# Two transformer layers: the second layer's up and down products out of halves, with the smaller work on VectorE and GpSimd put elsewhere

**Profiler page.** The page is one execution under the profiler, slowest core; times in us unless marked ns, Lnnn a source line. Parts: engine busy times, 40 slices in busy tenths (PEclk is TensorE's granted clock), DMA queues, the critical chain, the costliest instruction groups (busy, mean ns, idle before and its releaser), DMA issues.

```text
span 929.4 us, 16907 instructions
## 1 busy us (share of the span) xinstructions
PE 835.3 (90%) x6288; PEld 651.4 (70%) x6288; DVE 581.3 (63%) x1360; ACT 459.8 (49%) x1238; POOL 143.6 (15%) x153
## 2 busy tenths in 40 slices
PE   5746789999999887979989999999999999999997
PEld 1334557777677765757877788788787877887775
DVE  4775686867868564766664666566665675664710
ACT  2335456445463354445443745647457447465421
POOL 1221222223221120001000101011111010110111
PEclk9768799999999999889999999999999999999999
DMA  8240000000000000000011001001000010010000
GB/s 302 92 187 1 13 1 2 18 18 2 19 1 18 19 1 18 1 1 19 1 46 48 22 2 35 1 1 35 1 27 9 2 35 1 1 35 1 17 19 34
DMA packets 12543, 25.70 MB, mean 28 GB/s; under 512 B 2040, under 2 KB 7184, under 8 KB 11952
## 3 DMA queue, kind: packets, MB, share of 16 engines
q1 hardware_dynamic: 12464, 24.63, 7.7%
HBM read 22.46 MB, written 2.16 MB: 26 GB/s over the span
## 4 chain that ended last, share of the span: by engine, by line
PE 72%; DVE 16%; issue 5%; ACT 5%; SPq 1%; DMA 1%; POOL 0%; DVEq 0%; POOLq 0%; ACTq 0%
PE T L484 10%; PE T L341 9%; PE V L446 6%; PE T L364 6%; PE R L467 6%; PE T L353 6%; PE R L501 6%; PE T L383 5%; DVE nm L1082 4%; PE T L320 3%; PE T L492 2%; PE T L394 2%; PE R L432 2%; ACT pt L843 2%; PE R L484 2%
## 5 line engine op out<-in xcount | busy, mean ns | idle before, releaser
L853 ACT ACTIVATE pt<-T,negb 128x256 f32<-128x256 f32 x256 | 117.8, 475 | 57.2 <-DVE negb L1091 57.1
L484 PE MATMUL T<-h,ffn 128*128 128x256 f32 x576 | 134.3, 385 | 2.2 <-ACT pt L853 1.8
L1113 DVE TENSOR_TENSOR qk<-T,qk 128x512 fp32r<-128x512 f32 x64 | 44.3, 691 | 128.0 <-ACT qk L819 128.0
L484 PEld LDWEIGHTS T<-h,ffn 128*128 128x128 f32 x576 | 108.2, 192 | 18.4 <-issue 3.1
L341 PE MATMUL T<-hx,w_high 128*128 128x256 f32 x512 | 107.3, 293 | 4.1 <-issue 2.2
L1082 DVE TENSOR_REDUCE nm<-T 128x2 f32<-128x512 f32 x128 | 79.2, 680 | 46.0 <-PE T L394 45.8
L865 ACT COPY osb<-V 128x256 f32<-128x256 f32 x64 | 23.9, 373 | 160.8 <-PE V L446 160.4
L843 ACT ACTIVATE pt<-T 128x512 f32<-128x512 f32 x128 | 66.1, 603 | 66.8 <-PE T L417 66.8
L1100 DVE TENSOR_SCALAR pt<-pt,rinv 128x256 f32<-128x256 f32 x256 | 94.6, 432 | 2.2
L1088 DVE TENSOR_REDUCE negm<-T 128x2 f32<-128x512 f32 x128 | 82.0, 681 | 16.5 <-PE T L353 16.5
L341 PEld LDWEIGHTS T<-hx,w_high 128*128 128x128 f32 x512 | 83.7, 190 | 4.6 <-issue 4.4
(11 more groups left out here) (145 smaller groups left out, 1439.3 us busy)
## 6 DMA issues: line engine op xcount, KB each, us to landing
g<-gates SPq DMA_DIRECT2D x24, 256.0 KB, 3.4
w_raw<-in_W_qkv SPq DMA_DIRECT2D x1, 3072.0 KB, 10.0
X<-in_x SPq DMA_DIRECT2D x8, 256.0 KB, 10.3
ffn<-in_W SPq DMA_DIRECT2D x2, 1024.0 KB, 6.2
out<-X SPq DMA_DIRECT2D x8, 256.0 KB, 2.5
w_raw<-in_adaT SPq DMA_DIRECT2D x2, 768.0 KB, 5.5
w_raw<-in_W_mod SPq DMA_DIRECT2D x2, 768.0 KB, 8.4
wo<-in_W_out SPq DMA_DIRECT2D x1, 1024.0 KB, 12.1
```

The costliest lines, as they stand in the source:

```text
L484: ins = mm(bank[:, j * NTOK:(j + 1) * NTOK], ws[:, k, c:c + P], h2[:, k, :], start=(k == 0), stop=(k == FT - 1))
L853: ins = a.activation(weight(n, 2 * u + hh)[:, c], bank[:, c], ACT.Exp, bias=negb[:, u % 2, hh, t:t + 1], scale=SCALE[1], accum_out=rsum[:, ...
```

**Starting point.**

- time, median of 3 runs: 930.23 us (929.85 to 930.46)
- the profiled execution: 931.21 us, span 929.4 us
- PE busy: 835.3 us (90%), 6288 instructions
- DVE busy: 581.3 us (63%)
- ACT busy: 459.8 us (49%)
- POOL busy: 143.6 us (15%)
- chain that ended last: PE 72%, DVE 16%, issue 5%, ACT 5%
- mean granted TensorE clock: 0.962 of full speed
- one sum of a 128x512 tile into X on POOL (L693): 1268 ns

**Reference program.**

```python
mod = silu(c) @ W_mod + b_mod
sh_msa, sc_msa, g_msa, sh_mlp, sc_mlp, g_mlp = split(mod, 6)
h = layernorm(x) * (1 + sc_msa) + sh_msa
q, k, v = split(h @ W_qkv)                    # 16 heads of 64
a = softmax(q k^T / 8)
x = x + g_msa * ((a v) @ W_out + b_out)
h2 = layernorm(x) * (1 + sc_mlp) + sh_mlp
x = x + g_mlp * (gelu(h2 @ W1 + b1) @ W2 + b2)   # W1 256x1024, W2 1024x256
```

**Change tried.** In the second layer the up and down products run as three products of halves. For that, ScalarE casts W1 and W2 to their high halves and VectorE subtracts for the low ones, once, in eight pieces of 512 columns spread over six steps; W1 now lands in the place of the first layer's values, and its load no longer waits for the first layer's last hidden product. VectorE casts and subtracts the second norm's output (halve_tokens2, step 6); it casts the gelu's output in four pieces (steps 1 and 2), and GpSimd subtracts those. The subtraction for the first tokens (low_tokens) goes from GpSimd to VectorE. The cast of queries and keys of unit 3 goes from ScalarE to VectorE. VectorE's second norm, first norm and gate of the down product go to the place before the subtraction of a step's queries and keys. In second-layer steps GpSimd first waits for the maxima of the step; gated_bias goes from step 1 to 0, the power of the second norm from step 4 to 5. Many tiles are laid over others that are no longer used.

```diff
+            def hidden_second(n, i):
...
                 for j in range(2):
-                    c = (tile + j) * P
+                    c = (2 * i + j) * P
                     for k in range(FT):
-                        ins = mm(bank[:, j * NTOK:(j + 1) * NTOK], ws[:, k, c:c + P], h2[:, k, :], start=(k == 0), stop=(k == FT - 1))
+                        for e, (w, x) in enumerate([(w1_high, 0), (w1_low, 0), (w1_high, 1)]):
+                            ins = mm(bank[:, j * NTOK:(j + 1) * NTOK], w[:, k, c:c + P], h2x[:, x, k, :], start=(k + e == 0), stop=(k + e == FT + 1))
...
             def down_second(n, t):
...
                 for k in range(HID[1]):
-                    ins = mm(R[:, t * D:(t + 1) * D], hact[:, k, t * P:(t + 1) * P], w2[1][:, k, :], start=(k == 0), stop=(k == HID[1] - 1))
+                    for e, (x, w) in enumerate([(hact_high, w2_high), (hact_low, w2_high), (hact_high, w2_low)]):
+                        ins = mm(R[:, t * D:(t + 1) * D], x[:, k, t * P:(t + 1) * P], w[:, k, :], start=(k + e == 0), stop=(k + e == HID[1] + 1))
...
+piece1_at = {(NB, 6): [0], (NB, 7): [1], (NB + 1, 0): [2], (NB + 1, 1): [3]}
+piece2_at = {(NB + 2, 1): [0, 1], (NB + 2, 2): [2, 3]}
...
-            def low_tokens(n):
...
+            def after_maxima(n, u):
+                pool.wait_ge(bias_ok.sem, bias_ok.at(n, u + 1))
+            def low_hidden(n, i):
+                pool.wait_ge(ah_ok.sem, ah_ok.at(n, i + 1))
+                g.tensor_tensor(hact_low[:, 2 * i:2 * i + 2, :], hact[:, 2 * i:2 * i + 2, :], hact_high[:, 2 * i:2 * i + 2, :].bitcast(F32), ALU.subtract).then_inc(al_ok.sem, 1)
...
+                    if n >= NB:
+                        for m, w in unit_at(n, u + 2):
+                            after_maxima(m, w)
...
+            def high_up(i):    # ScalarE; high_down(i) alike
+                act.wait_ge(ffn_in[1], 16)
+                a.copy(piece1(w1_high, i), piece1(w1[1], i)).then_inc(wh1_ok, 1)
+            def low_up(i):     # low_down(i) alike
+                dve.wait_ge(wh1_ok, i + 1)
+                v.tensor_tensor(piece1(w1_low, i), piece1(w1[1], i), piece1(w1_high, i).bitcast(F32), ALU.subtract).then_inc(wl1_ok, 1)
...
+            def halve_tokens2(n):
+                dve.wait_ge(h2_ok.sem, h2_ok.at(n, 2))
+                v.tensor_copy(h2x[:, 0, :, :], h2[:, :, :]).then_inc(h2h_ok.sem, 1)
+                dve.wait_ge(h2h_ok.sem, h2h_ok.at(n, 1))
+                v.tensor_tensor(h2x[:, 1, :, :], h2[:, :, :], h2x[:, 0, :, :].bitcast(F32), ALU.subtract).then_inc(h2l_ok.sem, 1)
+            def high_hidden(n, i):
+                dve.wait_ge(a_ok.sem, a_ok.at(n, i + 1))
+                v.tensor_copy(hact_high[:, 2 * i:2 * i + 2, :], hact[:, 2 * i:2 * i + 2, :]).then_inc(ah_ok.sem, 1)
...
             def unit_heads(n, u):
+                if u == DVE_CAST:
+                    bank = filled(dve, "q1", n, u)
+                    v.tensor_copy(high.rearrange("p q c -> p (q c)"), bank[:, :]).then_inc(qka.sem, 1)
...
-                    if u == 5:
-                        for m in second(b):
-                            norm2(m)
                     for m, w in unit_at(n, u + 1):
                         for m in second(m):
                             normalise_weights(m, w)
+                    if u == 6:
+                        for m in second(b):
+                            halve_tokens2(m)
                     for m, w in unit_at(n, u + 2):
                         for m in second(m):
                             unit_maxima(m, w)
                     for m in second(n):
                         keep_turned(m, u)
+                    if u == 5:
+                        for m in second(d):
+                            gate_down(m)
+                        for m in second(b):
+                            norm2(m)
+                    if u == 2:
+                        for m in second(e):
+                            norm1(m)
+                    if u in (1, 2):
+                        for m in second(d):
+                            high_hidden(m, 2 * u - 2)
+                            high_hidden(m, 2 * u - 1)
                     for m, w in unit_at(n, u + 3):
                         for m in second(m):
                             unit_heads(m, w)
```

More of the change, by code:

```diff
@@ L32 @@
 RING = 12
+DVE_CAST = 3
 class Count:
@@ L99, in build @@
         wo = [sb("wo0", [P, KO[0], D]), sb("wo1", [P, KO[1], D])]
[L100 to L103, removed]
         X = sb("X", [P, NB, TT, D])
         pt = sb("pt", [P, RING, 512])
-        qk_odd = sb("qk_odd", [P, 4, 3, NTOK], F32R)
         osb = sb("osb", [P, RING, NTOK])
@@ L112, in build @@
         vf = area[:, :].rearrange("p (s t c) -> p s t c", s=2, t=TT)
-        vz = sb("vz", [P, 2, TT, HEADS, 32])
-        hact = sb("hact", [P, 8, NTOK])
         h = sb("h", [P, 2, FT, NTOK])
@@ L126, in build @@
         ident = sb("ident", [P, P])
-        sel0 = sb("sel0", [P, 4, P], F32R)
         negm, negb = sb("negm", [P, 2, TT]), sb("negb", [P, 2, 2, TT])
         rsum, rinv1 = sb("rsum", [P, 2, 2, TT]), sb("rinv1", [P, 2, 2, TT])
-        nm = sb("nm", [P, 2, TT, P])
-        nmT = sb("nmT", [P, 2, NTOK], F32R)
-        vt, vd, rinv = sb("vt", [P, 512]), sb("vd", [P, NTOK]), sb("rinv", [P, 16])
         mhalf = sb("mhalf", [P, TT])
@@ L140, in build @@
         wqk = sb("wqk", [P, 2, 16])
-        w_raw, w_first, cs, sq, qfull, m2, hss, hr, hn, qk_even = era(
+        w_raw, w_first, cs, sq, qfull, m2, hss, hr, hn, qk_even, vd, rinv, _, ffn, hact, qk_odd, vz, sel0, nm, nmT, vt = era(
             ("w_raw", [P, FT, 3072], F32), ("w_first", [P, FT, 768], F32), ("cs", [P, NB * TT, 2, 2, 16], F32), ("sq", [P, TT, 512], F32),
             ("qfull", [P, TT, HEADS, 16], F32), ("m2", [P, 2, HEADS, 12], F32),
-            ("hss", [P, TT, 32], F32), ("hr", [P, TT, 32], F32), ("hn", [P, TT, 32], F32), ("qk_even", [P, 4, 3, NTOK], F32R))
-        w_low, w_high, hx = era(("w_low", [P, FT, 3072], F32R), ("w_high", [P, FT, 3072], F32R), ("hx", [P, 2, 2, FT, NTOK], F32R))
+            ("hss", [P, TT, 32], F32), ("hr", [P, TT, 32], F32), ("hn", [P, TT, 32], F32), ("qk_even", [P, 4, 3, NTOK], F32R), ("vd", [P, NTOK], F32), ("rinv", [P, 16], F32), ("unused", [P, 176], F32),
+            ("ffn", [P, 18 * 256], F32), ("hact", [P, 8, NTOK], F32), ("qk_odd", [P, 4, 3, NTOK], F32R), ("vz", [P, 2, TT, HEADS, 32], F32),
+            ("sel0", [P, 4, P], F32R), ("nm", [P, 2, TT, P], F32), ("nmT", [P, 2, NTOK], F32R), ("vt", [P, 512], F32))
+        w_low, w_high, hx, w2_high, w2_low, _, hact_low, w1_high, h2x, w1_low, hact_high = era(
+            ("w_low", [P, FT, 3072], F32R), ("w_high", [P, FT, 3072], F32R), ("hx", [P, 2, 2, FT, NTOK], F32R),
+            ("w2_high", [P, 8, D], F32R), ("w2_low", [P, 8, D], F32R), ("unused2", [P, 512], F32), ("hact_low", [P, 8, NTOK], F32R),
+            ("w1_high", [P, FT, 1024], F32R), ("h2x", [P, 2, FT, NTOK], F32R), ("w1_low", [P, FT, 1024], F32R), ("hact_high", [P, 8, NTOK], F32R))
+        w1 = [ffn[:, 0:1536].rearrange("p (k n) -> p k n", k=FT), vz.rearrange("p s t h c -> p (s t h c)").rearrange("p (k n) -> p k n", k=FT)]
+        w3 = ffn[:, 1536:3072].rearrange("p (k n) -> p k n", k=FT)
+        w2 = [ffn[:, 3072:4608].rearrange("p (k n) -> p k n", k=HID[0]), ffn[:, 2048:4096].rearrange("p (k n) -> p k n", k=HID[1])]
         wqkv = [w_first, w_raw]
@@ L190, in build @@
         av_full, o_ok = count("av_full", 2, 8), count("o_ok", 0, 8)
+        wh1_ok, wl1_ok, wh2_ok, wl2_ok = sem("wh1_ok"), sem("wl1_ok"), sem("wh2_ok"), sem("wl2_ok")
+        h2h_ok, h2l_ok, ah_ok, al_ok = count("h2h_ok", 0, 1), count("h2l_ok", 0, 1), count("ah_ok", 0, 4), count("al_ok", 0, 4)
         wh_ok, wl_ok, hh_ok, hl_ok = sem("wh_ok"), sem("wl_ok"), count("hh_ok", 0, 1), count("hl_ok", 0, 1)
@@ L264, in piece, with piece1, piece2 @@
             return w[:, at[1], 2048 + 512 * at[0]:2560 + 512 * at[0]]
+        def piece1(w, i):
+            return w[:, i // 2, 512 * (i % 2):512 * (i % 2) + 512]
+        def piece2(w, i):
+            return w[:, 2 * i:2 * i + 2, :].rearrange("p k n -> p (k n)")
+        piece1_at = {(NB, 6): [0], (NB, 7): [1], (NB + 1, 0): [2], (NB + 1, 1): [3]}
+        piece2_at = {(NB + 2, 1): [0, 1], (NB + 2, 2): [2, 3]}
         def unit_tiles(u):
@@ L471, in hidden @@
             def hidden(n, i):
-                L = n // NB
-                pe.wait_ge(ffn_in[L], 16 * (3 - 2 * L))
+                pe.wait_ge(ffn_in[0], 16 * 3)
                 pe.wait_ge(h2_ok.sem, h2_ok.at(n, 2))
-                if n >= NB and i == 0:
+                bank, full = claim(pe, "hid", n, i)
+                for j in range(2):
+                    c = (2 * (i // 2) + j) * P
+                    for k in range(FT):
+                        ins = mm(bank[:, j * NTOK:(j + 1) * NTOK], (w1[0], w3)[i % 2][:, k, c:c + P], h2[:, k, :], start=(k == 0), stop=(k == FT - 1))
+                ins.then_inc(full, 1)
+            def hidden_second(n, i):
```

(84 more changed lines are left out.)

**Forecast.** TensorE was taken to bound the second layer: products save 13 to 18 us over eight passes, halving weights and the end cost 2 us each, GpSimd returns about 1 us a pass in places; forecast 916 us, between 909 and 926.

**Outcome.** The edit saved 1.3% of the run time.

The kernel with the change takes 917.12 us (915.49 to 919.96) against 929.69 us for the kernel before on the same chip: a ratio of 0.9865, 95% interval 0.9851 to 0.9879. The prediction said 916 us.

What follows compares the result with a forecast made beforehand.

Steps and rivals of the forecast that it cites:

- TensorE sets the time, and the products save 13 to 18 us: Second layer: TensorE is the busy engine; 32 up and down products a pass lose 1.6 to 2.3 us, eight passes 13 to 18.
- What is added, some 4 us a pass on VectorE, fits in: Second-layer passes: VectorE's added casts and subtractions, some 4 us a pass, fit; bare loop 6.34 us against TensorE's unit of 7.5.
- GpSimd no longer beside the weights' scaling gives back about 1 us a pass in places: Second-layer passes: moving GpSimd's work away from the scaling of the weights returns about 1 us a pass in places.
- Halving W1 and W2 costs perhaps 2 us in the turnover from the first layer to the second: Turnover between layers: halving both weights once, eight pieces on ScalarE and VectorE, costs perhaps 2 us.
- The end costs 2 us more: End of the kernel, where nothing else runs: waiting for the casts and GpSimd's last subtractions adds 2 us.
- The strongest way to the other side: VectorE-ScalarE loop, fullest units: the added 4 us a pass make TensorE wait, kernel 938 us; slower was given 0.08.

**Why the prediction was right.**

**The main cause.** A steady pass of the second layer (one sequence, from its first scores to those of the next) went from 63.57 to 60.06 us, because three products of halves take 0.36 us where a full (plain f32) product takes 0.43, and because work of VectorE and GpSimd was rearranged so that TensorE never waits in a steady pass. Neither does it alone: with all of the change but full products the pass took 62.29 us; with the products of halves, but the rearranged work back in its old places (all but the subtraction of the first tokens), it took 63.40 us, and the kernel 936.9 us, slower than before. The end, from the last scores on, where the last pass runs by itself, became 10.2 us longer, so that 12.6 us of 930 were gained and not over 20.

**TensorE sets the time, and the products save 13 to 18 us.** Right. The traces show 0.57 us less for eight products, 2.3 us less for the 32 of a pass; with full products put back the pass was 2.23 us longer, which over eight passes is 18 us, the upper end. The Trainium skill, "FP8 and Floating Point Precision", section "TensorE Precision Notes", states that true FP32 takes four passes through the PE array. The trace comes near: 0.431 us against 0.120 us is a factor of 3.6, and three products of halves save a sixth of the full one's time, not a quarter.

**What is added, some 4 us a pass on VectorE, fits in, since the loop from one of its subtractions to the next takes 6.34 us with nothing else in it, against 7.5 us of TensorE.** Right for the kernel as changed: TensorE has no wait in four steady passes. What was added takes 4.0 us a pass there, as forecast, yet VectorE is busy for 164.5 us in four passes where it was for 163.8: its scalings of the weights and of the maxima took 57.7 us before and 42.8 us after, 3.7 us a pass less, with GpSimd's additions no longer beside them. But the margin lies in the bare steps. With the work back in its old places the loop of one step was 9.65 us long, from subtraction to subtraction: the halves of the tokens and the statistics, 2.3 us, then GpSimd's power and the second norm, 1.5 us, all between the subtraction and the scaling of the weights. In the changed kernel the gate of the down product and the norm stand in the pause of some 1.9 us in which VectorE waits for ScalarE's cast anyway, and 0.64 us of the wait are left; VectorE's timeline after:

```profile
618.84 0.72 DVE L1103 TENSOR_SCALAR xn<-X,aggr,rstd 128x256 f32<-128x256 f32 x2
620.21 0.69 DVE L1166 TENSOR_TENSOR qk<-T,qk 128x512 fp32r<-128x512 f32 x1 [0.64 <-ACT qk L856]
```

**GpSimd no longer beside the weights' scaling gives back about 1 us a pass in places.** Right. With only GpSimd's work put back into its old places the pass was 0.7 to 0.9 us longer. Before, four scalings took 2.23 us beside an addition of GpSimd and 1.14 us without. The Trainium skill, "GPSIMD Engine Reference", section "1. Specifications", states that GpSimd shares its SBUF interfaces with VectorE, with contention for VectorE's instructions in a two-port mode or with two SBUF inputs. The traces agree that there is contention, for scalings and casts that read SBUF (a cast of 0.43 us took 1.22 us); in which mode these ran no run here shows.

**Halving W1 and W2 costs perhaps 2 us in the turnover from the first layer to the second.** Not seen, and too small to be seen in the whole: the time up to pass 11 fell by 4.4 us in the profiled executions, but kernels that are alike up to there differ in it by up to 5.6 us (556.4 to 562.0). Pass 10, in which W2 is halved and the second layer's new products first run, went from 69.9 to 66.3 us, as much less as a steady pass.

**The end costs 2 us more.** This term failed: it cost 10.2 us. The prediction counted the casts and the last subtractions on the path and left out two things that the change does there. First, the second norm was put behind the gate of the down product and its power behind the maxima. In a steady pass that is the pause; in the last ones the gate waits for the down product to end, so the norm, which had run beside that product, ran after it. The timeline of VectorE at the end of the kernel before, the norm ahead of the gate:

```profile
904.07 0.73 DVE L1053 TENSOR_SCALAR xn<-X,aggr,rstd 128x256 f32<-128x256 f32 x2 [0.81 <-POOL rstd L680]
907.84 0.69 DVE L1209 TENSOR_TENSOR dg<-R,g 128x512 f32<-128x512 f32 x1 [3.04 <-PE R L501]
```

and of GpSimd, VectorE and PE at the end of the kernel after:

```profile
884.37 0.70 POOL L703 TENSOR_TENSOR rstd<-msq,mhalf 128x2 f32<-128x2 f32 x1 [1.41 <-DVE msq L1099]
...
887.69 0.69 DVE L1282 TENSOR_TENSOR dg<-R,g 128x512 f32<-128x512 f32 x1 [3.40 <-PE R L524]
888.30 1.67 DVE L1103 TENSOR_SCALAR xn<-X,aggr,rstd 128x256 f32<-128x256 f32 x2
...
890.02 0.87 PE L323 MATMUL T<-ident,xn 128*128 128x128 f32 x4 [2.37 <-DVE xn L1103]
...
904.73 0.58 PE L524 MATMUL R<-w_high,hact_high 128*128 128x256 f32 x1 [3.29 <-POOL hact_low L747]
905.11 0.41 PE L524 MATMUL R<-w_high,hact_low 128*128 128x256 f32 x1
905.32 0.41 PE L524 MATMUL R<-w_low,hact_high 128*128 128x256 f32 x1
```

The norm's power had been ready since 885.1 us, and the norm began at 888.30 us, behind the gate. With the norm and its power put back for the last two passes, the last stretch was 4.2 us shorter and the kernel took 911.3 us. Second, each longer wait was followed by a stretch at half the granted clock (the column behind POOL's). Busy times in stretches of 4 us, kernel after:

```profile
890.00:894.00 4.00, 0.87 (x4) 0.47 (x4) 1.98 (x2) 1.02 (x2) 1.26 (x1) 0.54 0.34 112
894.00:898.00 4.00, 3.93 (x21) 3.93 (x22) 0.04 (x2) 0.84 (x2) 0.00 (x0) 0.61 0.00 0
902.00:906.00 4.00, 1.27 (x6) 1.27 (x7) 0.93 (x1) 0.37 (x2) 2.31 (x2) 0.75 0.00 0
906.00:910.00 4.00, 4.00 (x20) 4.00 (x20) 0.00 (x0) 0.00 (x0) 0.00 (x0) 0.50 0.00 0
```

and of the kernel before, around the last pass's wait before the down product:

```profile
916.00:920.00 4.00, 2.96 (x14) 2.33 (x13) 0.00 (x0) 0.84 (x2) 0.00 (x0) 1.00 0.00 0
```

After, TensorE waited 2.4 and 3.2 us before the up product and 3.3 us before the down product of the last pass, and both then began at 1.2 GHz: products stand 0.21 us apart there (905.11, 905.32) and not 0.12. From 904.73 to 910.66 us 28 products ran like this, some 2.6 us more than at the full clock, more than all of the last pass's products save. Before, the waits there were 1.0 to 1.2 us, and the clock stayed at 1.00 until TensorE had finished. With the last pass on full products and without its casts and subtractions the last stretch was 3.4 us shorter (913.2 us), although full products alone would make it some 2.3 us longer; with both edits it was 8.2 us shorter. How much of this the waits cost and how much the clock behind them was not tried apart.

So the total came out within 2 us of the forecast partly by luck, through two errors against each other. The terms of the forecast add up to 916 to 921 us (930 less 13 to 18, plus 4), and to less with what GpSimd gives back. The gain up to the last scores was taken for less than its 21.5 us, since the vanished waits and the products came to 3.5 us in every pass, and the loss at the end for a fifth of what it was.

**The strongest way to the other side: VectorE's added work lands in its loop with ScalarE, TensorE waits for it, 938 us.** It did not come, but it was the right danger: with the work back in its old places TensorE waited 9.3 us in three and a half passes, a steady pass kept almost nothing of the gain (63.40 us), and with the longer end (59.1 us against 54.3) the kernel took 936.9 us.

**What to carry to other kernels.**

A faster product pays only while the other engines' loop stays shorter than it; look for the engine's own pause in the timeline and put work there that nothing soon waits for, before counting its busy share. An order that is free in the steady state can cost at the end, where the pause becomes the path: go through the last iteration by itself, with the clock in view. Work of GpSimd beside VectorE's scalings is paid by VectorE, so its place in the step matters even when its own result isn't urgent.

**What the runs showed of the hardware.**

At the end of the kernel after, the granted clock stood at half behind waits of TensorE of 2.4 to 3.3 us, while it stayed full behind waits of 1.0 to 1.2 us in the kernel before, and the products behind one such wait lost more (2.6 us) than the halves had saved in the pass (2.3 us). VectorE's scalings, norms and casts out of SBUF were lengthened by 0.8 to 1.1 us while one GpSimd addition of 1.3 us ran, even a scaling on four columns (1.03 us against 0.17); a copy out of a bank that ran beside one in the kernel after took 0.68 us, as elsewhere.
